# Loading the routed experts' matrices by row gathers from GpSimd in one of four expert stages

### Which function is being tuned?

```python
def _L1_ffn_ref(x, ..., gate_w, W1, b1, W2, b2, rW1, rb1, rW2, rb2, coef_w, coef_b):
    ...  # layer norm, full attention, x = x + ctx @ Wo + bo
    xt = _ln(x, ln2_g, ln2_b).reshape(b * s, d)
    probs = softmax(xt @ gate_w)
    oh = one_hot(argmax(probs), E)
    xe = einsum('te,td->etd', oh, xt)
    he = gelu(einsum('etd,edf->etf', xe, W1) + b1[:, None, :])
    ye = einsum('etf,efd->etd', he, W2) + b2[:, None, :]
    moe_out = einsum('te,etd->td', oh, ye) * max(probs)
    rm = gelu(xt @ rW1 + rb1) @ rW2 + rb2
    coef = softmax(xt @ coef_w + coef_b)
    return x + moe_out * coef[:, 0:1] + rm * coef[:, 1:2]
```

### What does the change do?

GpSimd fills two tables of row numbers with iota at the start. In the expert stage behind the full attention SyncE leaves out the loads of experts 0 to 7 and keeps those of the ninth. GpSimd gathers them by row with indirect DMAs instead, one of 128 rows of 2 KB for W1 and four of 128 rows of 512 bytes for W2, behind the same waits. The gathers count on semaphores of their own, which VectorE's split and TensorE's down product wait for.

```diff
@@ -283,6 +284,8 @@
         vec_rows = sb("vec_rows", [P, P])
         vec = sb("vec", [P, P])
         b2_0 = sb("b2_0", [WARM, DIM])
+        w1_rows = sb("w1_rows", [P, EXPERTS], I32)
+        w2_rows = sb("w2_rows", [P, EXPERTS * FC], I32)
         b2_1 = sb("b2_1", [WARM, DIM])
 
         def C(name):
@@ -450,6 +453,7 @@
         gate_in, gate_exp = sem("gate_in"), sem("gate_exp")
         picks_ready, coef_ready, coefT_ready = sem("picks_ready"), sem("coef_ready"), sem("coefT_ready")
 
+        w1_rows_in, w2_rows_in = ([sem(f"{name}_{k}") for k in range(2)] for name in ("w1_rows_in", "w2_rows_in"))
         w1_in, w2_in = ([sem(f"{name}_{k}") for k in range(2)] for name in ("w1_in", "w2_in"))
         h_ready, gelu_done = sem("h_ready"), sem("gelu_done")
         y_done, y_free = sem("y_done"), sem("y_free")
@@ -654,7 +658,7 @@
             for dst, src in LOADS[FIRST:VECTORS]:
                 sp.dma_start(dst, src).then_inc(vec_loaded, 16)
 
-            def experts(layer, tiles, since=0, until=None):
+            def experts(layer, tiles, since=0, until=None, by_rows=False):
 
                 w1, w2 = d[f"L{layer}_ffn_W1"], d[f"L{layer}_ffn_W2"]
                 nblk = len(quads(tiles))
@@ -663,19 +667,23 @@
                 def load_first(e):
 
                     k = e % 2
-                    if n.w[k]:
+                    if n.w[k] and not (by_rows and e < EXPERTS):
 
                         sp.wait_ge(w1_split[k], n.w[k])
                     n.w[k] += 1
+                    if by_rows and e < EXPERTS:
+                        return
                     sp.dma_start(W1[k][:, :], w1[e] if e < EXPERTS else d["L1_ffn_rW1"]).then_inc(w1_in[k], 16)
 
                 def load_second(e):
 
                     k = e % 2
-                    if n.w2[k]:
+                    if n.w2[k] and not (by_rows and e < EXPERTS):
 
                         sp.wait_ge(y_done, n.u + 2 + nblk * max(e - 1, 0))
                     n.w2[k] += 1
+                    if by_rows and e < EXPERTS:
+                        return
                     sp.dma_start(W2[k][:, :, :], (w2[e] if e < EXPERTS else d["L1_ffn_rW2"]).rearrange("(c p) o -> p c o", p=P))\
                       .then_inc(w2_in[k], 16)
 
@@ -766,7 +774,7 @@
                     stacks(arg)
                 else:
                     stacks(arg)
-                    experts(1, arg.out_tiles)
+                    experts(1, arg.out_tiles, by_rows=arg is FULL)
 
             sp.wait_ge(x_final, 1)
             sp.dma_start(out_tok, tiles_of(X, QUARTER)).then_inc(out_stored, 16)
@@ -784,6 +792,8 @@
                 pool.wait_ge(pool_step, n.step)
 
 
+            pool.iota(w1_rows[:, :], [[P, EXPERTS]], base=0, channel_multiplier=1)
+            link(pool.iota(w2_rows[:, :], [[P, EXPERTS * FC]], base=0, channel_multiplier=1))
             for t in (b2_0, b2_1, vec_rows):
                 ins = pool.memset(t[:, :], 0.0)
                 if t is not vec_rows:
@@ -922,6 +932,35 @@
                 n.splits += mode.jobs
                 n.o += mode.jobs
 
+            def expert_rows(tiles):
+
+                w1 = d["L1_ffn_W1"].rearrange("e p f -> (e p) f")
+                w2 = d["L1_ffn_W2"].rearrange("e (c p) o -> (e c p) o", p=P)
+                nblk = len(quads(tiles))
+                before = len(quads(ALL)) * EXPERTS + len(quads(OWN)) * EXPERTS
+
+                def first(e):
+
+                    k = e % 2
+                    pool.wait_ge(w1_split[k], EXPERTS + e // 2)
+                    pool.indirect_dma_start(W1[k][:, :], None, w1, bass.IndirectOffsetOnAxis(ap=w1_rows[:, e:e + 1], axis=0))\
+                        .then_inc(w1_rows_in[k], 16)
+
+                def second(e):
+
+                    k = e % 2
+                    pool.wait_ge(y_done, before + 2 + nblk * max(e - 1, 0))
+                    for c in range(FC):
+                        pool.indirect_dma_start(W2[k][:, c, :], None, w2,
+                                                bass.IndirectOffsetOnAxis(ap=w2_rows[:, e * FC + c:e * FC + c + 1], axis=0))\
+                            .then_inc(w2_rows_in[k], 16)
+
+                first(0)
+                for e in range(EXPERTS):
+                    if e + 1 < EXPERTS:
+                        first(e + 1)
+                    second(e)
+
             for kind, arg in PLAN:
                 if kind == "moe":
                     n.xn += len(quads(ALL))
@@ -932,6 +971,8 @@
                     attention(arg)
                     if kind == "l1":
                         n.xn += len(quads(arg.out_tiles))
+                    if arg is FULL:
+                        expert_rows(arg.out_tiles)
 
         @block.tensor
         def _(pe):
@@ -1049,9 +1090,12 @@
 
             def down(k, u, w):
 
-
                 pe.wait_ge(gelu_done, FC * u + 2 * FC)
-                pe.wait_ge(w2_in[k], 16 * n.w2[k])
+                by_rows = min(max(n.w2[k] - EXPERTS, 0), EXPERTS // 2)
+                if 0 < n.w2[k] - EXPERTS <= EXPERTS // 2:
+                    pe.wait_ge(w2_rows_in[k], 16 * FC * by_rows)
+                else:
+                    pe.wait_ge(w2_in[k], 16 * (n.w2[k] - by_rows))
                 pe.wait_ge(y_free, u + 1)
                 y = pO[u % 2]
                 for r in range(w // P):
@@ -1823,7 +1867,11 @@
                 uses = n.w[k]
                 n.w[k] += 1
 
-                dve.wait_ge(w1_in[k], 16 * uses + 16)
+                by_rows = min(max(n.w[k] - EXPERTS, 0), EXPERTS // 2)
+                if 0 < n.w[k] - EXPERTS <= EXPERTS // 2:
+                    dve.wait_ge(w1_rows_in[k], 16 * by_rows)
+                else:
+                    dve.wait_ge(w1_in[k], 16 * (n.w[k] - by_rows))
                 dve.tensor_copy(W1S[k][0][:, :], W1[k][:, :]).then_inc(w1_high[k], 1)
                 dve.wait_ge(w1_high[k], uses + 1)
                 dve.tensor_tensor(W1S[k][1][:, :], W1[k][:, :], W1S[k][0][:, :].bitcast(F32), ALU.subtract).then_inc(w1_split[k], 1)
```

More of the change, by code:

```diff
@@ L13 @@
 F32R = mybir.dt.float32r
+I32 = mybir.dt.int32
 P = 128
```

### Where does the old version spend its time?

One profiled execution on the slowest core, in us unless ns is written; L12 is line 12 of the kernel. 1 busy time (PEld: TensorE's weight loads), 2 busy tenths in 40 slices (PEclk: granted clock), 3 DMA queues, 4 the chain that ended last, 5 costly groups with the idle time before them and its releaser, 6 DMA issues.

```text
span 1319.8 us, 26549 instructions; the slowest of 8 cores (1312.0 to 1319.8 us)
## 1 busy us (share of the span) xinstructions
PE 1127.6 (85%) x11087; PEld 765.0 (58%) x11087; DVE 726.6 (55%) x1515; ACT 625.5 (47%) x861; POOL 159.7 (12%) x347
## 2 busy tenths in 40 slices
PE   4999999879799999979998489999799985963869
PEld 4999999534354445548997112222389982551348
DVE  5322222577877777736323788888242234734844
ACT  3434444346555555554443057777644431431663
POOL 4000000138641010030001100000000000101100
PEclk9999999879899999997999679999989997986889
DMA  6000000032121111000100311110011104203113
GB/s 147 19 17 25 17 13 5 1 39 31 22 26 26 19 24 27 2 26 26 47 25 9 37 16 24 14 14 2 25 41 33 41 9 136 67 3 87 42 42 108
DMA packets 46585, 44.01 MB, mean 33 GB/s; under 512 B 8865, under 2 KB 32514, under 8 KB 46466
## 3 DMA queue, kind: packets, MB, share of 16 engines
q1 hardware_dynamic: 44738, 38.98, 13.8%
q10 hardware_dynamic: 1728, 3.34, 0.8%
HBM read 26.04 MB, written 5.44 MB: 24 GB/s over the span
## 4 chain that ended last, share of the span: by engine, by line
PE 64%; DVE 22%; ACT 5%; SPq 4%; DMA 3%; issue 3%; POOL 0%; DVEq 0%; ACTq 0%
PE pO L1059 18%; PE banks L1046 15%; DVE negmax L1958 14%; PE pO L1261 7%; PE banks L1226 4%; PE banks L1204 4%; PE pO L1275 2%; SPq L596 2%; PE banks L1184 2%; DMA QS<-max_rows 2%; PE pO L958 1%; DVE XN L1662 1%; PE banks L987 1%; ACT PT_more L1557 1%; PE pO L1157 1%
## 5 line engine op out<-in xcount | busy, mean ns | idle before, releaser
L1958 DVE TENSOR_REDUCE negmax<-banks 128x2 f32<-128x1024 f32 (+4 forms) x384 | 397.1, 1065 | 120.0 <-PE banks L1204 66.0
L1482 ACT ACTIVATE hidden<-banks,bias 128x512 f32<-128x512 f32 (+1 forms) x300 | 190.3, 662 | 252.9 <-PE banks L1046 252.7
L1059 PEld LDWEIGHTS pO<-W,hidden 128*128 128x128 f32 x2256 | 262.8, 192 | 4.8
L1059 PE MATMUL pO<-W,hidden 128*128 128x128 f32 x2256 | 263.7, 275 | 0.0
L1802 DVE SCALAR_TENSOR_TENSOR X<-pO,coef,X 128x128 f32<-128x128 f32 x282 | 79.9, 345 | 319.4 <-PE pO L1059 319.3
L1046 PE MATMUL banks<-XS,W1S 128*128 128x512 f32 (+1 forms) x900 | 221.4, 397 | 2.8 <-ACT hidden L1482 1.8
L1557 ACT ACTIVATE XN<-banks 128x1024 f32<-128x1024 f32 x160 | 163.4, 1026 | 92.5 <-PE banks L1184 55.7
L1046 PEld LDWEIGHTS banks<-XS,W1S 128*128 128x128 f32 x900 | 164.2, 197 | 34.6 <-issue 5.0
L1204 PE MATMUL banks<-KS,QS 48*128 48x512 bf16 x704 | 135.4, 394 | 54.7 <-DVE negmax L1958 26.3
L1226 PE MATMUL banks<-QS,KS 51*128 51x512 bf16 (+3 forms) x768 | 123.0, 351 | 31.2 <-DVE negmax L1958 22.2
L1204 PEld LDWEIGHTS banks<-KS,QS 48*128 48x128 bf16 x704 | 33.7, 95 | 167.7 <-issue 105.5
(11 more groups left out here) (232 smaller groups left out, 1006.7 us busy)
## 6 DMA issues: line engine op xcount, KB each, us to landing
W<-in_L_ffn_W_dram SPq DMA_DIRECT2D x64, 256.0 KB, 2.9
k_stack_dram<-Kp ACTq DMA_DIRECT2D x12, 272.0 KB, 4.5
KS<-k_stack_dram SPq DMA_DIRECT2D x28, 102.0 KB
KS<-Kp SPq DMA_DIRECT2D x52, 51.0 KB
QS<-Qp SPq DMA_DIRECT2D x50, 48.0 KB
KS<-Kp SPq DMA_DIRECT2D x52, 34.0 KB
QS<-Qp SPq DMA_DIRECT2D x50, 32.0 KB
q_stack_dram<-Qp SPq DMA_DIRECT2D x6, 256.0 KB, 5.7
```

The source lines that it names most:

```text
L1059: ins = pe.matmul(y[:, r * P:(r + 1) * P], hidden[u % 2][:, c, r * P:(r + 1) * P], W2[k][:, c, :], start=(c == 0), stop=(c == FC - 1))
L1482: act.activation(hidden[u % 2][:, c, 0:w], pU[c][:, 0:w], ACT.Gelu, bias=bias1[k][:, c:c + 1]).then_inc(gelu_done, 1)
L1958: dve.tensor_reduce(dst, src, AX_X, ALU.max, negate=True).then_inc(a_free, 1)
```

### How fast was the old version?

| what | value |
|---|---|
| time, median of 3 runs | 1327.76 us |
| profiled execution: its own time | 1321.58 us |
| profiled execution: span of the slowest core | 1319.8 us |
| TensorE matmul busy | 1127.6 us, 85% |
| VectorE busy | 726.6 us, 55% |
| ScalarE busy | 625.5 us, 47% |
| GpSimd busy | 159.7 us, 12% |
| mean DMA rate | 33 GB/s |

### What was predicted before the run?

The prediction took TensorE to bound the kernel where the change acts, with gathers and iotas hidden in slack. It summed 0 to 1 us on 1327.8 and predicted 1327 us, range 1320 to 1338.

### What happened to the run time?

Run time stayed within half a per cent, up by 0.32%.

Over 37 runs of each kernel the changed one took 1329.27 us (median) and the one before 1325.24 us. The ratio is 1.0032, with a 95% interval of 1.0022 to 1.0042: slower by about 4 us. The medians are over all runs, while the ratio leaves out those runs, of either kernel, in which the cores of a die show a lower clock and the time is some per cent longer.

The account below looks back on a forecast made before the run.

Parts of the forecast that it names:

- TensorE bounds the expert stage and nothing there waits for a matrix: Expert stage behind the full attention: up and down products alternate without a gap, 12.65 us for an expert of two units.
- a gather may cost GpSimd up to 2.4 us before anything waits: Expert stage: four gathers of a second matrix may take 9.6 us, 2.4 us each, before TensorE waits.
- The way to lose that the forecast named: Expert stage: gathers of about 3.3 us set a 16.5 us period, adding 27 us: 1355 us; slower by over 2%: 0.06.
- the iotas hide at the start: Kernel start: two small iotas precede GpSimd's memsets, and 1.4 us of them is hidden before SyncE's load at 2.86 us.
- The step that failed: End of full attention: first gathers go out after GpSimd's last work there, well before the first split; sum 0 to 1 us.
- gathers as such are dear: Follow-up experiments' rival: gathers cost time wherever they run, in the expert stage too; ratio stays at 1.002 to 1.003.

### Why was the prediction wrong?

The main cause: the first gathers overtake a small copy that TensorE waits for, because a wait was lost with the move. In the kernel before, SyncE issued the last copy of the full attention's row maxima, waited until it had landed, and only then issued the experts' first weights. The gathers do not wait for this copy, and GpSimd has its last piece of attention work ahead of it, so they are in flight when the copy is issued. The copy lands 1.8 us late (mean of eight cores: 6.58 us from the start of GpSimd's last split of the row maxima into bf16 parts to the scores behind the copy, 4.78 before), TensorE idles, its granted clock falls from 1.00 to 0.50 (2.4 to 1.2 GHz), and the rest of the attention up to the experts' first up product takes 40.39 us in place of 36.39. With all gathers held back until the attention was over the kernel took 0.9997 (0.9985 to 1.0009) of the time before, against 1.0032 (1.0022 to 1.0042) for the change as it was made.

- **Forecast: no change, 1327 us in a range of 1320 to 1338.** The measured median, 1329.27 us, lies in the range, and within the 2% that were given a chance of 0.92, but the kernel is slower beyond the uncertainty of the measurement, by 0.32%, where no loss was forecast. That the figure came so close is partly luck: the 3 runs behind the 1327.76 us of the kernel before lie 2.5 us above the median of 37 (1325.24 us). The forecast does not quite follow from its own sum either, which adds 0 to 1 us to 1327.8.
- **Forecast: TensorE bounds the expert stage and nothing there waits for a matrix.** Held: 113.21 us after against 112.98 before, with the up and down products at 2.75 to 2.76 and 3.57 us in both.
- **Forecast: a gather may cost GpSimd up to 2.4 us before anything waits.** Held with room: mostly 0.94 us, one every 1.22 to 1.25 us, so five take about 6.2 us of the 12.65 us of an expert. The way to lose that the forecast named, 3.3 us for each gather, was the wrong one.
- **Forecast: the iotas hide at the start.** Held: 0.13 and 0.15 us, and SyncE's load behind them begins at 2.86 us as before.
- **The step that failed: the first gathers "go out when GpSimd has done its last work of the attention, well before the first split", for a sum of 0 to 1 us.** That they are early was right, and taken for harmless. The forecast kept the waits that release the buffers and left out that SyncE also waited for the copy before the first load, and so what else is in the DMA queues at that moment. The trace of the kernel before shows it: SyncE issues the copy 2.09 us after the split (918.03 against 915.94 us on core 1), waits for its landing, and issues the weights only at 920.80 us. In place of 0 to 1 us this step cost 1.8 us for the copy and 4.0 us behind it.
- **Rival: gathers as such are dear.** Refuted from both sides. With SyncE's plain loads of the same 768 KB put ahead of the copy, and no gather at all, the kernel took 1.0047 (1.0032 to 1.0062) of the time before, and the copy was late too (5.89 us in place of 4.78). With all 40 gathers behind the attention nothing was lost (0.9997).
- **The clock multiplies the delay.** With the copy held up alone, by six loads of 64 bytes each, a delay of 2.05 us drew another 2.9 us behind it, and the kernel took 1.0036 (1.0022 to 1.005) of the time before. No gather is in that kernel. On five cores its clock stayed down about as long as in the changed kernel, and the stretch behind the copy took 40.0 to 40.9 us (39.9 to 41.0 in the changed kernel); on the three where it came back soon, 37.2 to 37.9 us. The Trainium skill, "TensorE: Matmul & The Clock Gate", section "What's actually happening", says that the clock has two states, 1.2 and 2.4 GHz, and that TensorE's recent activity decides between them; the rows here agree, with 1.00 before the idle time and 0.50 behind it.
- **How the copy is held up.** With only the two gathers of first matrices (512 KB) ahead of it, it was nearly as late as with all (6.45 us against 6.58). On core 1 of the changed kernel the packets of the first copy, issued at 921.78 us, ran from 924.06 us, among those of the first gather, which ran from 922.93 us. The Trainium skill, "DMA: Bandwidth & Descriptors", section "SWDGE vs HWDGE vs iDMA", says that DMAs from GpSimd and from SyncE are served by the same 16 engines, each taking its queues in turn; that the packets of both mix in the trace agrees with it.

The two delays, 1.8 and 4.0 us, add up to 5.8 us in one profiled execution of each kernel, while the medians differ by 4.0 us. The time is that of the slowest core, and its other stages vary by several us: the stretch between the first two expert stages (the causal attention) took 362.7 to 369.9 us on the eight cores of the kernel before. That this hides part of a loss that every core has is likely, not shown.

One thing is left open. With the gathers held only until the copy had landed, the copy was in time (4.80 us) but the stretch behind it still took 39.01 us in place of 36.39 in the mean. Two causes are mixed in this. On two cores the clock fell after 1.48 us of idle time; the same happened on one core when no gather ran at that moment (gathers held until the attention was over, 1.49 us, 38.90 us for the stretch), so the gathers need not be its cause. On three cores, all of one die, ScalarE stood idle for up to 5.9 us while the gathers ran, released by something that the trace does not name. No core of the changed kernel or of the kernel before, with plain loads at that moment, shows this. Whether gathers hold up ScalarE, and how, wasn't tried further; with the gathers held to the end of the attention it was gone.

### What carries over to other kernels?

When loads move from one engine's queue to another's, look not only at whether they come early enough but at what they can now overtake: the old engine's program may have kept them behind a small transfer that somebody waits for, by a wait that does not stand at the loads themselves. Give such bulk loads a wait on that transfer, or on the end of the stage, when there is slack for it; here the first gather could go out behind the attention and still be 15 us early. Price a wait of TensorE at more than its length: here 1.1 to 2.05 us of delay drew 2.9 to 4.0 us behind them through the clock.

### What did the runs show of the hardware that was not expected?

- A gather of 128 rows held GpSimd for the same time, mostly 0.94 to 0.96 us, whether its rows had 2 KB (first matrices) or 512 bytes (second ones); some took up to 1.16 us, and the first of all took 1.19 us on every core. The 40 gathers and two iotas raised GpSimd's busy time from 159.7 to 198.5 us.
- How long TensorE stood idle at the copy did not settle by itself whether its clock fell. In the four kernels with a late copy the idle time was 2.28 to 3.73 us, and the clock fell on all 32 cores. In the three with the copy in time it was 1.42 to 1.51 us, and the clock stayed at 1.00 right behind it on 21 of 24 cores but fell on three, after 1.48, 1.48 and 1.49 us, while it stayed up on others after 1.50 and 1.51 us.
- ScalarE stood idle for 5.92 us, most of it with its inputs there, while gathers ran beside it, in one kernel and on three cores of one die (3.13 and 3.59 us on the other two). The cause is not known.
